# Two-layer graph network on one core: layer 1's edge weights made turned, with the bias in ACT's copy, and one bank for the segment sums

## The chip, the cores and the metric

One core of one Trainium2 chip runs the whole program. The metric is the device time of one execution in microseconds (us).

## The reference

Two message-passing layers over 12500 nodes and 200000 edges with 128 features, all in float32; the edges are sorted by their target `dst`.

```python
h = maximum(layernorm(x), 0)
agg = segment_sum(h[src], dst)                                # layer 0
x = x + agg @ W_rel.T + b_rel + h @ W_root.T
h = maximum(layernorm(x), 0)
w = silu(edge_attr_50 @ We1 + be1) @ We2 + be2                # layer 1: one weight row per edge
agg = segment_sum(h[src] * w, dst)
x = x + silu(agg @ Wn1 + bn1) @ Wn2 + bn2
```

## The kernel before

The edges are cut into 391 blocks of 512 (four tiles of 128 edges), the blocks into 23 iterations of 17, and an iteration into six groups of three blocks (the last has two). Each layer is a loop over the iterations, after a setup that works out `h` and turns it, four transposes to a bank (L359). Because edges are sorted, the targets of a group lie in one window of 128 nodes, so that a segment sum is a product of the block's rows with a one-hot of 128 columns (`one_hot`, L711; it compares `dst_rel` with a counting row `iota_ps` in PSUM).

Every engine runs its own program, and semaphores order them:

- POOL (`gather`, L320) fetches the source rows, 128 rows an instruction, four instructions a block, into `rows`, which holds 17 blocks. Before a group it waits on `s_seg` until the segment sum of the same group one iteration back is done.
- PE, in layer 1, goes through the blocks in an order written out by hand. At block u it issues the hidden layer of block u + 2 (`edge_hidden`, L410, one product of 512 columns), the edge weights of block u + 1 (`edge_weights`, L416, four products of 128 columns), waits for the messages of block u, and issues their segment sum (`segment_sum`, L370, four products). The profile counts two matmul instructions for each float32 product. Once an iteration it adds a node update (L424, L430) for 512 nodes whose sums are complete.
- ACT applies silu to the hidden layer (`edge_silu`, L578) and issues the loads of edge attributes (`load_ef`, L572) and the stores of results (L564).
- DVE adds the bias to the edge weights in PSUM (`edge_bias`, L817), multiplies them with the gathered rows in place (`message`, L825), and in the second block of each group adds the finished sum of the group before to `agg` (`add_window`, L723) and makes the next one-hot.
- SP loads the indices and the rows of the node update.

The edge weights come out of PE with edges on partitions, `hidden` being the stationary operand:

```python
for t in range(TB):
    mm = pe.matmul(ew_ps[u % 2][:, t * D:(t + 1) * D], hidden[:, u % 2, t * P:(t + 1) * P],
                   we2_sb[:, :], start=True, stop=True)
```

PSUM has eight banks: `iota_ps`, two for segment sums (by the group's parity), two for hidden layers, two for edge weights and one for the node update. Layer 0 has the same gathers, one-hots and sums, without edge weights.

Of the kernel before, what the change touches and what calls it, by code (L numbers as in the profile page):

```python
# [7 lines left out]
ALU = mybir.AluOpType  # L8
# [3 lines left out]
P = 128  # L12
N_NODES = 12500
N_EDGES = 200000
D = 128
D_EDGE = 50
EPS = 1e-5
TB = 4
# [22 lines left out]
def build(nc, x, src_cols, dst_cols, dst_blocks, ef_blocks, w_rel_t, w_root_t, b_rel, we1, be1, we2, be2,  # L41
# [12 lines left out]
    with ExitStack() as ctx:  # L54
# [36 lines left out]
        wn1_sb, wn2_sb = sb("wn1_sb", [D, D]), sb("wn2_sb", [D, D])  # L91
        be1_col, bn1_col = sb("be1_col", [D, 1]), sb("bn1_col", [D, 1])
        b_rel_all, be2_all, bn2_all = sb("b_rel_all", [P, D]), sb("be2_all", [P, D]), sb("bn2_all", [P, D])

# [17 lines left out]
        def work_sets(k):  # L112
# [13 lines left out]
        node_t, node_o = [node, hid_ps[0], ew_ps[0]], [node, *seg]  # L126

# [3 lines left out]
                 *(s.rearrange("p (t f) -> p t f", t=TB) for s in (hT[0], aggT[0]))]  # L131
        h_turn = [*hid_ps, *ew_ps, seg[0]]
        assert LATE <= 3
# [13 lines left out]
        s_onehot = sem("s_onehot")  # L147
        s_bn, s_recip, s_add = sem("s_bn"), sem("s_recip"), sem("s_add")
        s_stats, s_std, s_shift, s_h = sem("s_stats"), sem("s_std"), sem("s_shift"), sem("s_h")
        s_ef = [sem("s_ef_a"), sem("s_ef_b")]  # L150
        s_hid, s_silu, s_ew, s_msg = sem("s_hid_done"), sem("s_silu"), sem("s_ew_done"), sem("s_msg")

        s_nx, s_nT, s_nbias = sem("s_nx"), sem("s_nT"), sem("s_nbias")
# [63 lines left out]
        def _(sp):  # L217
# [18 lines left out]
            for dst, w in ((w_rel_sb, w_rel_t), (w_root_sb, w_root_t), (we1_sb, we1), (we2_sb, we2),  # L236
                           (wn1_sb, wn1), (wn2_sb, wn2), (be1_col, be1), (bn1_col, bn1)):
                sp.dma_start(dst[:, :], w).then_inc(s_wts, 16)
            for dst, b in ((b_rel_all, b_rel), (be2_all, be2), (bn2_all, bn2)):
                sp.dma_start(dst[:, :], b.to_broadcast([P, D])).then_inc(s_wts, 16)  # L240
# [104 lines left out]
        def _(pe):  # L345
            pe.sem_inc(s_seg[0], G)
            pe.sem_inc(s_seg[1], G)
            for r in range(H_SETS):
                pe.sem_inc(s_hstore[r], 16)
                pe.sem_inc(s_hcopy[r], 1)  # L350
# [14 lines left out]

            def segment_sum(layer, u):
                g, k = u // GB, u % GB
                last = u == blocks_of(g)[-1]
                for t in range(TB):
                    mm = pe.matmul(seg[g % 2][:, 0:P], rows[:, u, t, :], onehot[:, g % 2, k * TB + t, :],  # L370
                                   start=(k == 0 and t == 0), stop=(last and t == TB - 1))
                if last:
                    mm.then_inc(s_seg[layer], 1)
# [12 lines left out]
            with pe.Fori(0, passes) as p:  # L386
                for g in range(G):
                    pe.wait_ge(s_onehot, p * (N_SUMS + 1) + (g + 1))
                    for u in blocks_of(g):
                        pe.wait_ge(s_h, p * U + (u + 1))  # L390
                        segment_sum(0, u)
                with pe.Fori(1, ITERS) as it:
                    i = p * ITERS + it
                    steps = node_update0(p * (ITERS - 1) + it - 1, 0)
                    for g in range(G):
                        if g in steps:
                            steps[g]()
                        pe.wait_ge(s_onehot, i * G + p + (g + 1))
                        pe.wait_ge(s_rows[0][g], landed(i, g))
                        for u in blocks_of(g):  # L400
                            segment_sum(0, u)
            hold(pe, s_acc[0], passes * N_SUMS + 1)
            with pe.Fori(0, n_late) as j:
                side_by_side([node_update0(passes * (ITERS - 1) + j * LATE + r, r) for r in range(LATE)])

            def edge_hidden(i, u):
                g, k = u // GB, u % GB
                if k == 0:
                    pe.wait_ge(s_ef[g % 2], i * (8 * G) + 16 * (g // 2 + 1))
                pe.matmul(hid_ps[u % 2][:, :], we1_sb[:, :], ef[g % 2][:, k, :], start=True, stop=True  # L410
                          ).then_inc(s_hid, 1)
# [22 lines left out]

            edge_hidden(0, 0)
            edge_hidden(0, 1)
            edge_weights(0, 0)
            with pe.Fori(0, passes) as p:
                with pe.Fori(0, ITERS) as it:
                    i = p * ITERS + it  # L440
                    steps = node_update1(loop_group(it), i, 0, i * G + 1)
                    for u in range(U):
                        if u in steps:
                            steps[u]()
                        if u + 2 < U:
                            edge_hidden(i, u + 2)
                            edge_weights(i, u + 1)
                        elif u + 1 < U:
                            edge_weights(i, u + 1)
                            edge_hidden(i + 1, u + 2 - U)  # L450
                        else:
                            edge_hidden(i + 1, u + 2 - U)
                        pe.wait_ge(s_msg, i * U + (u + 1))
                        segment_sum(1, u)
                        if u + 1 == U:
                            edge_weights(i + 1, 0)
            hold(pe, s_silu, passes * ITERS * U + 2)
            with pe.Fori(0, n_late) as j:
# [5 lines left out]
        def _(act):  # L464
# [111 lines left out]
            def edge_silu(i, u):  # L576
                act.wait_ge(s_hid, i * U + (u + 1))
                nc.scalar.activation(hidden[:, u % 2, :], hid_ps[u % 2][:, :], ACT.Silu,  # L578
                                     bias=be1_col[:, :]).then_inc(s_silu, 1)

            load_ef(0, 0)
            load_ef(0, 1)
            with act.Fori(0, passes) as p:
# [10 lines left out]
            edge_silu(passes * ITERS, 0)  # L594
            edge_silu(passes * ITERS, 1)
            hold(act, s_ew, passes * ITERS * U + 1)
            for b in range(2):
# [7 lines left out]
        def _(dve):  # L605
# [112 lines left out]
            def add_window(layer, i, it, g):  # L718
# [3 lines left out]
                dve.wait_ge(s_seg[layer], summed(i, g))  # L722
                v.tensor_tensor(window, seg[g % 2][:, 0:P], window, ALU.add).then_inc(s_acc[layer], 1)  # L723

# [113 lines left out]
            def edge_blocks(i, it, first):  # L838
                steps = node_update1(i, 0, i + 1)
                edge_bias(i, 0)  # L840
                for u in range(U):
                    g, k = u // GB, u % GB
                    message(i, u)
                    if k == 1:
                        if g > 0:
                            add_window(1, i, it, g - 1)
                        elif not first:
                            add_window(1, i - 1, it - 1, G - 1)
                        one_hot(it + (g + 1) // G, (g + 1) % G)
                    if u + 1 < U:  # L850
                        edge_bias(i, u + 1)
                    if u in steps:
                        steps[u]()
# [54 lines left out]
```

## Time and profile before

| | |
|---|---|
| median of 3 runs | 4831.68 us (4816.43 to 4837.42) |
| the profiled execution | 4849.66 us, span 4847.9 us |
| mean granted TensorE clock | 0.665 |
| PE, DVE, ACT, POOL busy | 50%, 26%, 10%, 61% of the span |

A busy share is an average over the whole span, in which setup, layer 0 (to about 2420 us) and layer 1 follow each other. "remote" as the releaser of a wait means that the trace names no instruction that ended it; "issue" means that the engine waited for nothing that the profile shows. A granted clock of 1.0 is the higher of TensorE's two levels, 0.5 the lower. PEld are weight loads, which overlap the products.

### The profile page before, as it was taken

The page shows a single profiled execution, that of the slowest core. Times are in us where ns is not written, and L with a number is a line of the kernel's source. Part 1 is how long each engine was busy: PE and PEld are TensorE (multiplying, and loading weights), DVE is VectorE, ACT ScalarE, POOL GpSimd, SP SyncE. Part 2 cuts the span into 40 slices and gives each one's busy share as a digit, 9 for nine tenths or more (in the row PEclk, how much of TensorE's full clock was granted, in tenths as well). Part 3 has the DMA queues.
Part 4 walks back from the last instruction along what each step waited for, and adds up shares of the span by engine and source line. Part 5 has one row for each costly group of instructions (what it writes and reads, how often), then busy time and mean ns, then how long its engine had stood idle before and what let it go on. Part 6 is the DMA issues. An engine that isn't in the chain of part 4 may idle for free.

```text
span 4847.9 us, 35780 instructions
## 1 busy us (share of the span) xinstructions
PE 2418.4 (50%) x10938; PEld 1841.8 (38%) x10938; DVE 1276.0 (26%) x2181; ACT 479.4 (10%) x842; POOL 2970.8 (61%) x3135
## 2 busy tenths in 40 slices
PE   1332323232323232322447677777666777767667
PEld 0322322232222222222334445555454555544545
DVE  2511111111111111111323333333333333333334
ACT  3400000000000000000101111111111111111111
POOL 5366666666666666666465656666656666656662
PEclk9755556555656565655667767777767777767777
DMA  5222222222221222222222222222222222222222
GB/s 135 61 53 52 55 53 56 54 53 53 56 54 51 56 55 54 51 56 55 62 59 61 65 62 64 65 69 64 65 61 64 65 67 66 64 61 64 64 63 59
DMA packets 230579, 296.77 MB, mean 61 GB/s; under 512 B 68580, under 2 KB 160278, under 8 KB 230433
## 3 DMA queue, kind: packets, MB, share of 16 engines
q0 software_dynamic: 100096, 205.20, 16.8%
q10 hardware_dynamic: 61378, 60.59, 4.6%
q1 hardware_dynamic: 69086, 30.79, 2.4%
q8 instruction: 6, 0.10, 0.0%
q14 instruction: 13, 0.10, 0.0%
HBM read 269.87 MB, written 26.48 MB: 61 GB/s over the span
## 4 chain that ended last, share of the span: by engine, by line
another core or an unknown queue 44%; PE 26%; issue 17%; DVE 10%; DVEq 2%; ACT 1%; POOL 0%; DMA 0%; ACTq 0%; SPq 0%; POOLq 0%
PE seg_a L370 7%; PE seg_b L370 5%; PE ew_a L416 4%; PE ew_b L416 3%; DVE onehot L711 3%; PE hid_b L410 3%; PE hid_a L410 2%; DVE ew_a L817 2%; DVE rows L825 2%; DVE ew_b L817 1%; DVEq L719 1%; PE node L430 0%; DVE e_stats L625 0%; PE node L381 0%
## 5 line engine op out<-in xcount | busy, mean ns | idle before, releaser
L320 POOL DMA_INDIRECT rows<-h_rows,idx x3060 | 2905.5, 950 | 1783.2 <-issue 952.2
L370 PE MATMUL seg_a<-onehot,rows 128*128 128x128 f32 x3312 | 662.9, 358 | 1136.9 <-DVE onehot L711 445.2
L370 PEld LDWEIGHTS seg_a<-onehot,rows 128*128 128x128 f32 x3312 | 601.9, 268 | 1221.4 <-issue 934.2
L370 PE MATMUL seg_b<-onehot,rows 128*128 128x128 f32 x2944 | 572.5, 340 | 809.3 <-issue 576.9
L370 PEld LDWEIGHTS seg_b<-onehot,rows 128*128 128x128 f32 x2944 | 504.8, 249 | 855.7 <-issue 659.9
L711 DVE TENSOR_TENSOR onehot<-iota_ps,dst_rel 128x1536 f32<-128x1536 f32 (+1 forms) x278 | 461.3, 1659 | 1.0 <-DVE dst_rel L699 0.6
L817 DVE TENSOR_TENSOR ew_a<-ew_a,be_all 128x512 f32<-128x512 f32 x207 | 144.6, 699 | 1044.7 <-remote 703.2
L416 PE MATMUL ew_b<-we_sb,hidden 128*128 128x128 f32 x1472 | 289.3, 357 | 224.6 <-ACT hidden L578 177.1
L416 PEld LDWEIGHTS ew_b<-we_sb,hidden 128*128 128x128 f32 x1472 | 245.2, 252 | 406.5 <-ACT hidden L578 210.3
L416 PEld LDWEIGHTS ew_a<-we_sb,hidden 128*128 128x128 f32 x1664 | 268.6, 245 | 246.3 <-issue 169.0
L416 PE MATMUL ew_a<-we_sb,hidden 128*128 128x128 f32 x1664 | 310.8, 345 | 81.4 <-ACT hidden L578 55.2
L723 DVE TENSOR_TENSOR agg<-seg_a,agg 128x128 f32 x138 | 40.3, 292 | 963.2 <-remote 883.0
L723 DVE TENSOR_TENSOR agg<-seg_b,agg 128x128 f32 x138 | 40.1, 290 | 866.1 <-remote 787.0
L817 DVE TENSOR_TENSOR ew_b<-ew_b,be_all 128x512 f32<-128x512 f32 x184 | 128.2, 697 | 508.1 <-remote 199.7
L578 ACT ACTIVATE hidden<-hid_a,be_col 128x512 f32<-128x512 f32 x208 | 142.9, 687 | 1106.9 <-remote 522.7
L578 ACT ACTIVATE hidden<-hid_b,be_col 128x512 f32<-128x512 f32 x185 | 126.9, 686 | 961.1 <-remote 486.7
L410 PE MATMUL hid_a<-ef_a,we_sb 50*128 50x512 f32 x278 | 196.9, 795 | 20.5 <-DMA ef_a<-ef_blocks 20.5
L410 PE MATMUL hid_b<-node_work,we_sb 50*128 50x512 f32 x230 | 173.1, 841 | 0.0
L825 DVE TENSOR_TENSOR rows<-ew_a,rows 128x512 f32<-128x512 f32 x207 | 143.2, 692 | 22.7 <-DMA rows<-h_rows,idx 13.2
L825 DVE TENSOR_TENSOR rows<-ew_b,rows 128x512 f32<-128x512 f32 x184 | 127.0, 690 | 7.9
L511 ACT ACTIVATE n_std<-n_mv,eps 128x4 f32<-128x4 f32 x25 | 7.4, 297 | 1041.4 <-issue 673.7
L523 ACT ACTIVATE hT<-agg 128x512 f32 x23 | 14.5, 629 | 851.3 <-DMA y_rows<-ys 845.7
(122 smaller groups left out, 1148.4 us busy)
## 6 DMA issues: line engine op xcount, KB each, us to landing
rows<-h_rows,idx POOLq DMA_INDIRECT x3060
ef_a<-ef_blocks ACTq DMA_DIRECT2D x70, 300.0 KB
node_work<-ef_blocks ACTq DMA_DIRECT2D x47, 300.0 KB
xs<-x SPq DMA_DIRECT2D x40, 256.0 KB
ys<-y_rows SPq DMA_DIRECT2D x26, 256.0 KB
out<-xs ACTq DMA_DIRECT2D x26, 256.0 KB
y_rows<-ys ACTq DMA_DIRECT2D x25, 256.0 KB
h_rows<-node_work ACTq DMA_DIRECT2D x23, 256.0 KB
```

The lines of the kernel that those rows point to most:

```text
L320: pool.indirect_dma_start(out=rows[:, u, t, :], out_offset=None, in_=table, in_offset=bass.IndirectOffsetOnAxis(ap=idx[:, j:j + 1], axis=0 ...
L370: mm = pe.matmul(seg[g % 2][:, 0:P], rows[:, u, t, :], onehot[:, g % 2, k * TB + t, :], start=(k == 0 and t == 0), stop=(last and t == TB ...
L410: pe.matmul(hid_ps[u % 2][:, :], we1_sb[:, :], ef[g % 2][:, k, :], start=True, stop=True).then_inc(s_hid, 1)
L416: mm = pe.matmul(ew_ps[u % 2][:, t * D:(t + 1) * D], hidden[:, u % 2, t * P:(t + 1) * P], we2_sb[:, :], start=True, stop=True)
L511: nc.scalar.activation(n_std[:, r, :], n_mv[:, r, :, 1], ACT.Sqrt, bias=eps[:, :]).then_inc(s_nstd, 1)
L523: nc.scalar.activation(hT[r], h_table[:, bass.ds(g * BLOCK, BLOCK)], ACT.Copy)
L578: nc.scalar.activation(hidden[:, u % 2, :], hid_ps[u % 2][:, :], ACT.Silu, bias=be1_col[:, :]).then_inc(s_silu, 1)
L711: return v.tensor_tensor(onehot[:, g % 2, 0:tiles, :], iota_ps[:, 0:P].unsqueeze(1).to_broadcast([P, tiles, P]), dst_rel[:, bass.ds(it * U ...
L719: base = dve.value_load(base_row[0:1, bass.ds(it * G + g, 1)], min_val=0, max_val=BASE_MAX)
L723: v.tensor_tensor(window, seg[g % 2][:, 0:P], window, ALU.add).then_inc(s_acc[layer], 1)
L817: v.tensor_tensor(ew, ew, be2_all[:, :].unsqueeze(1).to_broadcast([P, TB, D]), ALU.add).then_inc(s_add, 1)
L825: v.tensor_tensor(rows[:, u, :, :], ew, rows[:, u, :, :], ALU.mult).then_inc(s_msg, 1)
```

## The change

In layer 1 the edge weights of a block are made in one product of 512 columns with `we2_sb` as the stationary operand, so that features lie on partitions ("turned"). It writes over the block's hidden layer in PSUM. ACT copies it to SBUF (`weights`, which lies in `agg[0]`, free in layer 1) and adds the bias, now one value a partition. Four PE transposes bring it back to edges on partitions, in `ew_ps`. DVE's `edge_bias` is gone.

On PE, block u now stands for the hidden layer of u + 2, the product of u + 1, the transposes of u and the segment sum of u - 1. There are three hidden banks and one bank for layer 1's sums; `add_window` of a group comes behind the first message of the next group in place of the second, and PE waits for it ahead of the next group's first sum. ACT works on silu of block u + 1 and then on the copy of block u. Layer 0 keeps two banks, the second now being an edge weight bank. The title that the change came with also names a counting row of the one-hot in PSUM; the diff has no line of it.

```diff
-        seg = [bank("seg_a"), bank("seg_b")]
-        hid_ps, ew_ps = [bank("hid_a"), bank("hid_b")], [bank("ew_a"), bank("ew_b")]
+        seg_ps = bank("seg")
+        hid_ps = [bank("hid_a"), bank("hid_b"), bank("hid_c")]
+        ew_ps = [bank("ew_a"), bank("ew_b")]
         node = bank("node")
+        seg = [[seg_ps, ew_ps[0]], [seg_ps, seg_ps]]
+        weights = agg[0][:, 0:2 * BLOCK].rearrange("p (b e) -> p b e", e=BLOCK)
...
-            def segment_sum(layer, u):
+            def segment_sum(layer, i, u):
                 g, k = u // GB, u % GB
+                if layer == 1 and k == 0:
+                    pe.wait_ge(s_acc[1], i * G + (g + 1))
...
-            def edge_hidden(i, u):
+            def edge_hidden(i, u, freed):
                 g, k = u // GB, u % GB
+                if freed is not None:
+                    hold(pe, s_weights, freed + 1)
...
             def edge_weights(i, u):
                 pe.wait_ge(s_silu, i * U + (u + 1))
+                pe.matmul(hid_ps[u % 3][:, :], we2_sb[:, :], hidden[:, u % 2, :], start=True, stop=True
+                          ).then_inc(s_ew_t, 1)
+
+            def edge_turned(i, u):
+                pe.wait_ge(s_weights, i * U + (u + 2))
                 for t in range(TB):
-                    mm = pe.matmul(ew_ps[u % 2][:, t * D:(t + 1) * D], hidden[:, u % 2, t * P:(t + 1) * P],
-                                   we2_sb[:, :], start=True, stop=True)
-                mm.then_inc(s_ew, 1)
+                    tr = pe.transpose(ew_ps[u % 2][:, t * P:(t + 1) * P], weights[:, u % 2, t * P:(t + 1) * P],
+                                      ident[:, :])
+                tr.then_inc(s_ew, 1)
...
                         if u + 2 < U:
-                            edge_hidden(i, u + 2)
+                            edge_hidden(i, u + 2, i * U + u)
                             edge_weights(i, u + 1)
+                            edge_turned(i, u)
...
-                        pe.wait_ge(s_msg, i * U + (u + 1))
-                        segment_sum(1, u)
+                        if u > 0:
+                            summed_block(u - 1)
+                    summed_block(U - 1)
...
+            def edge_weights(i, u):
+                act.wait_ge(s_ew_t, i * U + (u + 1))
+                nc.scalar.activation(weights[:, u % 2, :], hid_ps[u % 3][:, :], ACT.Identity,
+                                     bias=be2_col[:, :]).then_inc(s_weights, 1)
...
                     for u in range(U):
-                        edge_silu(i, u)
                         g = u // GB
                         if u == blocks_of(g)[-1]:
                             load_ef(it + (g + 2) // G, (g + 2) % G)
+                        if u + 1 < U:
+                            edge_silu(i, u + 1)
+                        else:
+                            edge_silu(i + 1, 0)
+                        edge_weights(i, u)
...
-            def edge_bias(i, u):
+            def message(i, u):
                 dve.wait_ge(s_ew, i * U + (u + 1))
-                ew = ew_ps[u % 2][:, :].rearrange("p (t f) -> p t f", t=TB)
-                v.tensor_tensor(ew, ew, be2_all[:, :].unsqueeze(1).to_broadcast([P, TB, D]),
-                                ALU.add).then_inc(s_add, 1)
-
-            def message(i, u):
-                dve.wait_ge(s_add, i * U + (u + 1))
...
                     message(i, u)
-                    if k == 1:
+                    if k == 0:
                         if g > 0:
                             add_window(1, i, it, g - 1)
                         elif not first:
                             add_window(1, i - 1, it - 1, G - 1)
+                    if k == 1:
                         one_hot(it + (g + 1) // G, (g + 1) % G)
-                    if u + 1 < U:
-                        edge_bias(i, u + 1)
```

## Rows read from the trace of the kernel before

**Rows 1.** Windows: length, busy time by engine (instructions), granted clock, DMA share, GB/s.
```profile
2475.00:4777.00 2302.00, 1615.83 (x6915) 1151.80 (x6916) 782.72 (x1052) 294.98 (x417) 1414.80 (x1496) 0.71 0.25 65
3480.00:3585.00 105.00, 75.10 (x317) 53.89 (x316) 35.68 (x48) 13.43 (x19) 64.32 (x68) 0.70 0.25 64
4787.00:4815.00 28.00, 27.31 (x154) 19.57 (x152) 17.39 (x23) 5.04 (x8) 0.00 (x0) 0.94 0.11 29
```

**Rows 2.** Timeline of POOL, one iteration: gathers with longer idle time before them.
```profile
3526.73 0.95 POOL L320 DMA_INDIRECT rows<-h_rows,idx  x1 [8.12 <-PE seg_a L370]
...
3544.57 0.95 POOL L320 DMA_INDIRECT rows<-h_rows,idx  x1 [3.14 <-remote]
...
3562.60 0.94 POOL L320 DMA_INDIRECT rows<-h_rows,idx  x1 [3.32 <-remote]
...
3580.58 0.95 POOL L320 DMA_INDIRECT rows<-h_rows,idx  x1 [3.28 <-remote]
...
3582.75 0.95 POOL L320 DMA_INDIRECT rows<-h_rows,idx  x1 [1.22 <-issue]
...
3599.22 0.94 POOL L320 DMA_INDIRECT rows<-h_rows,idx  x1 [3.01 <-remote]
...
3631.96 0.94 POOL L320 DMA_INDIRECT rows<-h_rows,idx  x1 [8.04 <-PE seg_a L370]
```

**Rows 3.** Timeline of all engines from one stop of POOL to the next.
```profile
3543.74 0.70 DVE L817 TENSOR_TENSOR ew_a<-ew_a,be_all 128x512 f32<-128x512 f32 x1 [7.14 <-PE ew_b L416]
...
3545.22 2.08 PE L370 MATMUL seg_a<-onehot,rows 128*128 128x128 f32 x8 [1.52 <-DVE rows L825]
...
3548.93 2.07 PE L410 MATMUL hid_b<-node_work,we_sb 50*128 50x512 f32 x2
...
3550.93 2.08 PE L416 MATMUL ew_a<-we_sb,hidden 128*128 128x128 f32 x8
3551.04 0.69 ACT L578 ACTIVATE hidden<-hid_b,be_col 128x512 f32<-128x512 f32 x1 [6.48 <-PE hid_b L410]
...
3552.80 1.91 PE L370 MATMUL seg_a<-onehot,rows 128*128 128x128 f32 x8
...
3554.64 1.12 PE L410 MATMUL hid_a<-node_work,we_sb 50*128 50x512 f32 x2
...
3555.69 1.16 PE L416 MATMUL ew_b<-we_sb,hidden 128*128 128x128 f32 x8
...
3557.67 1.12 PE L410 MATMUL hid_b<-node_work,we_sb 50*128 50x512 f32 x2
...
3558.72 1.16 PE L416 MATMUL ew_a<-we_sb,hidden 128*128 128x128 f32 x8
3561.77 0.70 DVE L817 TENSOR_TENSOR ew_b<-ew_b,be_all 128x512 f32<-128x512 f32 x1 [7.30 <-remote]
3561.91 0.69 ACT L578 ACTIVATE hidden<-hid_b,be_col 128x512 f32<-128x512 f32 x1 [3.77 <-remote]
```

**Rows 4.** Timeline of the last stretch, behind the last gather.
```profile
4794.09 1.12 PE L410 MATMUL hid_b<-ef_a,we_sb 50*128 50x512 f32 x2
...
4795.15 1.16 PE L416 MATMUL ew_a<-we_sb,hidden 128*128 128x128 f32 x8
...
4796.14 1.06 PE L370 MATMUL seg_b<-onehot,rows 128*128 128x128 f32 x8
...
4797.13 1.12 PE L410 MATMUL hid_a<-ef_a,we_sb 50*128 50x512 f32 x2
...
4798.29 0.69 ACT L578 ACTIVATE hidden<-hid_a,be_col 128x512 f32<-128x512 f32 x1 [2.35 <-PE hid_a L410]
```

**Rows 5.** Groups by line, whole span, ACT.
```profile
L489 ACT ACTIVATE agg<-seg_a 128x512 f32 x5 | 3.0, 597 | 4.1 <-PE seg_a L359 4.1
```

**Rows 6.** Timeline of setup, PE: transposes of one bank.
```profile
142.72 1.12 PE L359 MATMUL seg_a<-ident,node_work 128*128 128x128 f32 x4 [0.42 <-ACT node_work L478]
```

**Rows 7.** Windows: a stretch of setup in which PE only transposes.
```profile
100.00:145.00 45.00, 20.09 (x72) 12.88 (x72) 31.27 (x175) 39.53 (x98) 0.00 (x0) 1.00 0.66 187
```

More of the change, by code:

```diff
@@ L151, in build @@
         s_hid, s_silu, s_ew, s_msg = sem("s_hid_done"), sem("s_silu"), sem("s_ew_done"), sem("s_msg")
+        s_ew_t, s_weights = sem("s_ew_turned"), sem("s_weights")
         s_nx, s_nT, s_nbias = sem("s_nx"), sem("s_nT"), sem("s_nbias")
@@ L236, in _ @@
             for dst, w in ((w_rel_sb, w_rel_t), (w_root_sb, w_root_t), (we1_sb, we1), (we2_sb, we2),
-                           (wn1_sb, wn1), (wn2_sb, wn2), (be1_col, be1), (bn1_col, bn1)):
+                           (wn1_sb, wn1), (wn2_sb, wn2), (be1_col, be1), (be2_col, be2), (bn1_col, bn1)):
                 sp.dma_start(dst[:, :], w).then_inc(s_wts, 16)
-            for dst, b in ((b_rel_all, b_rel), (be2_all, be2), (bn2_all, bn2)):
+            for dst, b in ((b_rel_all, b_rel), (bn2_all, bn2)):
                 sp.dma_start(dst[:, :], b.to_broadcast([P, D])).then_inc(s_wts, 16)
@@ L347, in _ @@
             pe.sem_inc(s_seg[1], G)
+            pe.sem_inc(s_weights, 1)
             for r in range(H_SETS):
@@ L364, in _ @@
             pe.wait_ge(s_wts, 16 * N_WTS)
-            def segment_sum(layer, u):
+            def segment_sum(layer, i, u):
                 g, k = u // GB, u % GB
+                if layer == 1 and k == 0:
+                    pe.wait_ge(s_acc[1], i * G + (g + 1))
                 last = u == blocks_of(g)[-1]
                 for t in range(TB):
-                    mm = pe.matmul(seg[g % 2][:, 0:P], rows[:, u, t, :], onehot[:, g % 2, k * TB + t, :],
+                    mm = pe.matmul(seg[layer][g % 2][:, 0:P], rows[:, u, t, :], onehot[:, g % 2, k * TB + t, :],
                                    start=(k == 0 and t == 0), stop=(last and t == TB - 1))
@@ L404, in _ @@
                 side_by_side([node_update0(passes * (ITERS - 1) + j * LATE + r, r) for r in range(LATE)])
-            def edge_hidden(i, u):
+            def edge_hidden(i, u, freed):
                 g, k = u // GB, u % GB
+                if freed is not None:
+                    hold(pe, s_weights, freed + 1)
                 if k == 0:
                     pe.wait_ge(s_ef[g % 2], i * (8 * G) + 16 * (g // 2 + 1))
-                pe.matmul(hid_ps[u % 2][:, :], we1_sb[:, :], ef[g % 2][:, k, :], start=True, stop=True
+                pe.matmul(hid_ps[u % 3][:, :], we1_sb[:, :], ef[g % 2][:, k, :], start=True, stop=True
                           ).then_inc(s_hid, 1)
@@ L433, in node_update1 @@
                 return {4: hidden_layer, 7: product}
-            edge_hidden(0, 0)
-            edge_hidden(0, 1)
+            edge_hidden(0, 0, None)
+            edge_hidden(0, 1, None)
             edge_weights(0, 0)
@@ L441, in _, with summed_block @@
                     steps = node_update1(loop_group(it), i, 0, i * G + 1)
+                    def summed_block(u):
+                        pe.wait_ge(s_msg, i * U + (u + 1))
+                        segment_sum(1, i, u)
                     for u in range(U):
@@ L445, in _ @@
                         if u + 2 < U:
-                            edge_hidden(i, u + 2)
+                            edge_hidden(i, u + 2, i * U + u)
                             edge_weights(i, u + 1)
+                            edge_turned(i, u)
                         elif u + 1 < U:
                             edge_weights(i, u + 1)
-                            edge_hidden(i + 1, u + 2 - U)
-                        else:
-                            edge_hidden(i + 1, u + 2 - U)
-                        pe.wait_ge(s_msg, i * U + (u + 1))
-                        segment_sum(1, u)
-                        if u + 1 == U:
+                            edge_hidden(i + 1, 0, i * U + (u + 1))
+                            edge_turned(i, u)
+                        else:
+                            edge_hidden(i + 1, 1, i * U + (u + 1))
+                            edge_turned(i, u)
                             edge_weights(i + 1, 0)
+                        if u > 0:
+                            summed_block(u - 1)
+                    summed_block(U - 1)
+            hold(pe, s_weights, passes * ITERS * U + 2)
             hold(pe, s_silu, passes * ITERS * U + 2)
@@ L577, in edge_silu @@
                 act.wait_ge(s_hid, i * U + (u + 1))
-                nc.scalar.activation(hidden[:, u % 2, :], hid_ps[u % 2][:, :], ACT.Silu,
+                nc.scalar.activation(hidden[:, u % 2, :], hid_ps[u % 3][:, :], ACT.Silu,
                                      bias=be1_col[:, :]).then_inc(s_silu, 1)
+            def edge_weights(i, u):
+                act.wait_ge(s_ew_t, i * U + (u + 1))
+                nc.scalar.activation(weights[:, u % 2, :], hid_ps[u % 3][:, :], ACT.Identity,
+                                     bias=be2_col[:, :]).then_inc(s_weights, 1)
             load_ef(0, 0)
             load_ef(0, 1)
+            edge_silu(0, 0)
             with act.Fori(0, passes) as p:
@@ L591, in _ @@
                             load_ef(it + (g + 2) // G, (g + 2) % G)
+                        if u + 1 < U:
[3 more added lines that the diff above has]
+                        edge_weights(i, u)
                         if u in steps:
                             steps[u]()
-            edge_silu(passes * ITERS, 0)
             edge_silu(passes * ITERS, 1)
-            hold(act, s_ew, passes * ITERS * U + 1)
+            edge_weights(passes * ITERS, 0)
+            hold(act, s_ew, passes * ITERS * U)
             for b in range(2):
@@ L722, in add_window @@
                 dve.wait_ge(s_seg[layer], summed(i, g))
-                v.tensor_tensor(window, seg[g % 2][:, 0:P], window, ALU.add).then_inc(s_acc[layer], 1)
+                v.tensor_tensor(window, seg[layer][g % 2][:, 0:P], window, ALU.add).then_inc(s_acc[layer], 1)
             def edge_stats(p, u):
```

17 lines of the change are left out of this document (8 added, 9 removed).

## The prediction

> **What bounds the kernel now.** The page's shares, in the table above, say only that no engine is full over the whole span, so I went to the stretch that the change touches. In the windows view 22 iterations of layer 1 (1496 gathers, 68 each) take 2302 us, 104.6 us each; in 105 us PE is busy 75.1, DVE 35.7, ACT 13.4, at a mean granted clock of 0.70 [rows 1]. The reader is to see that DVE and ACT cannot be the bound by work.
>
> Next, POOL's own timeline over one iteration [rows 2]. The twelve gathers of a group run from 3544.57 to 3559.28 (3562.60 less the gap of 3.32), and the last takes 0.95: one every 1.25 us, 0.30 of it idle. 68 of them are 85.0 us. The rest are gaps, 3.14, 3.32, 3.28, 1.22, 3.01 and 8.04 us, less the 0.30 that lies between any two: 20.2 us. The sum is 105.2, and 3526.73 to 3631.96 is 105.23. So the iteration is POOL's issue plus the waits of `gather` for `s_seg`, for a segment sum one iteration back. The most that any change of layer 1 can take from an iteration is these 20 us.
>
> Then what ends those waits [rows 3]. POOL gathers from 3544.57 on, and for a time PE's results arrive at once: `hid_b` ends at 3551.00, and ACT starts on it at 3551.04. From about 3556 on they don't. PE issues `ew_b` at 3555.69, `hid_b` at 3557.67 and has no more to issue from 3559.88; yet DVE starts on `ew_b` at 3561.77 and ACT on `hid_b` at 3561.91, both "remote", both after POOL's twelve gathers have ended at 3559.28. At 3562.60 POOL goes on. Such a gap of about 3 us stands at four group ends of the iteration [rows 2]. In the last stretch no gather runs, the granted clock is 0.94 [rows 1], and `hid_a`, from 4797.13 on and 1.12 long, is taken up by ACT at 4798.29 [rows 4]; a block there costs PE 3.04 us and nothing is late. I therefore read layer 1 as a lock: POOL issues a group (15 us); some 11 us, or some 30 matmul instructions, after it began, PE's completions stop arriving; they arrive together about 2.5 us after POOL falls idle (3559.28 to 3561.77); that completes the sum for which POOL waits. So 18 us pass per group of three blocks, 3 of them idle on POOL. Which path of the chip is behind it these rows don't say.
>
> The Trainium skill (SBUF — State Buffer, section Who interferes with whom) says that PE never waits on anyone and that DMA does not contend with a compute engine. The trace disagrees: 7.30 and 3.77 us of waiting stand in front of two issued products while gathers run. By the page's rule those waits would be plain dependencies, and the time would be that of the fast rival below, 4757 us.
>
> **The change part by part.** *Removed: DVE's bias add* (`edge_bias`, L817), 0.70 us a block [rows 3]. DVE is busy a third of the iteration, so by itself this is worth nothing, except where it comes first behind a release: from 3543.74 to 3545.22 bias and multiply run, and PE stands for 1.52 us. *Added: ACT's `edge_weights`*, one 128x512 pass a block. A pass with a function takes 0.69 us [rows 3], a plain copy from PSUM 0.597 [rows 5]; I take 0.69. ACT goes from 13.4 to 13.4 + 17 x 0.69 = 25 of 105 us: hidden (uncovered, 12 us an iteration). Behind a release, one pass of ACT or DVE (0.7) stands before PE's next piece in place of two (1.4), since up to five pieces of a block's work (hidden, product, transposes, sum, next hidden) can be issued without a late result, against four before.
>
> *PE: four products become one 512-wide product.* The nearest row is the hidden layer, also 512 columns: 2.0 us at the lower level (3548.93 to 3550.93), 1.05 at the higher (4794.09 to 4795.15); the four products take 1.87 and 1.0 [rows 3, 4]. So +0.13 and +0.05. *PE: four transposes added.* Layer 1 has none, but setup does: four take 1.12 us alone [rows 6]. In a stream the end of one overlaps the next, as with the sums (1.91 us long, 1.84 from start to start at 3552.80), and a lone run shows its start too, so I take 0.9. The granted clock reads 1.00 there [rows 7]; products take about half as long at the higher level as at the lower, so the bounds are 0.45 and 1.1, and I take 0.9 at both levels, as the row has it. A block on PE goes from 2.0 + 1.87 + 1.84 = 5.7 to 6.75 us at the lower level and from 3.04 to 4.0 at the higher. With 3.8 or 2.0 us of node products (one 512-wide, four narrow) an iteration of PE work goes from 101 to 119 us, or from 54 to 70.
>
> Does that fit into the lock? Of the 18 us between two releases, 0.75 go to the first ACT or DVE pass; then PE runs at the lower level for about 9.25 us (before, 3545.22 to 3554.6): 1.37 blocks; then at the higher, half a block (2 us) on time and five pieces, 1.25 blocks, in 5 us. That is 17 us for 3.1 blocks, and three are needed. Before, issue ended 16.1 us behind the release (3543.74 to 3559.88). So it fits with about one microsecond to spare, and the iteration keeps its 105 us, give or take one.
>
> *The tail* hides nothing: 17 blocks without gathers at the higher level, +1.0 each, +17 us (bounds 8 and 20).
>
> *One bank for the sums, window added a block earlier.* PE's first product of a group now waits for `add_window` of the group before, with all later pieces queued behind it. The nearest row for the addition is DVE's pass of 512 columns, 0.70 us [rows 3], and it has a quarter of the columns; three PE pieces (4.9 us) lie between: hidden, except behind a release, where it adds about 0.3 us or cuts the batch by a piece. I charge 0.5 us an iteration, 11 in all; bounds 0 and 1.5 (five releases). *`summed_block` one block later* moves all sums alike, and POOL is 17 blocks ahead; it is paid once, some 4 us. *The holds on `s_weights`, the third hidden bank, `load_ef` on ACT's queue, the bias as a column on SP's* issue the same number of DMAs from the same queues: nothing. `iota_ps`, the counting row in PSUM, is in both kernels: nothing.
>
> Sum: 17 + 11 + 4 = +32 us. The profiled execution took 4849.66 us (span 4847.9), 0.37% over the median of 4831.68; I add to the median: 4864 us.
>
> **The rivals.** *PE falls short (slower).* 75.1 us less 3 of node work is 4.24 us a block, 45% of the way from 3.04 to 5.7; at the same mix it becomes 5.24, or 92 us of 105 with the node work. If a piece misses its release, POOL's gap grows by a multiply and a sum, 0.7 + 1.9 us; in two to four of five cycles that is 5 to 9 us an iteration, 110 to 200 us: 4950 to 5050. It decides as soon as the microsecond of slack is gone. Chance 0.20.
>
> *The clock stays at the lower level (much slower).* Then an iteration is PE's 119 us: 14 x 22 + 17 = +325, 5157. For it: the transposes in setup are slow where the grant reads 1.00 [rows 6, 7]. Against it: products, which reach the higher level in every cycle now, still make up most of a block. Chance 0.08. The Trainium skill (TensorE: Matmul & The Clock Gate, Part 4: PE-mode transpose) says that the full clock does not engage for transposes; it speaks for this case, and no row here shows transposes among products.
>
> *The gaps shrink (faster).* With a shorter chain behind each release and 16 matmul instructions a block in place of 18, PE finishes the sum earlier. POOL still pays five releases of about 2.9 us: 85.9 + 14.5 = 100.4 us, 22 x -4.2 + 17 = -75, 4757. It decides where the gap of 8.04 us falls to about 3. Against it: the other gaps follow POOL's own stop and not PE's work. Chance 0.22.
>
> *The change does nothing that POOL sees*, and the transposes run at twice the rate in the tail: 0 to +15, 4840. For it: the gaps' likeness. Chance 0.12.
>
> **How the numbers follow.** The lock as summed has 0.38; its own range is 4835 to 4900. One half percent, about what a measurement of this kernel can tell from none, is 24 us: 4808 to 4856. Of the lock 0.13 lies inside, of "nothing" all 0.12: same 0.25. Slower: 0.25 of the lock + 0.20 + 0.08 = 0.53, of which 0.05 goes to faster, for the 0.7 us behind each of 110 releases (77 us) if they are gained while the lock holds: slower 0.48, faster 0.27. The range 4740 to 5050 leaves out the lower clock and the edges of two other cases, under 0.2.
>
> **What would show it.** Right: POOL's gaps of about 3 us once a group stay, iterations of 104 to 107 us; DVE's bias line is gone and ACT has a second pass of 0.69; PE is busy 90 us or more of 105; the tail behind the last gather is some 17 us longer. Wrong: gaps of 5 us or more in most groups (PE short), a granted clock near 0.5 (lower level), groups without a gap (faster). If PE's results arrive on time while gathers run, the lock was not what I took it for.

## The result, and the profile after

The changed kernel takes 4788.05 us (median of 6 runs, 4773.69 to 4804.17) against 4834.55 for the kernel before on the same chip: a ratio of 0.9906 (95% interval 0.9877 to 0.9935), faster by 0.94%. Beside the later experiments it measured 0.992 (0.9891 to 0.9948). The prediction said 4864, most likely slower; the time lies in its wide range (4740 to 5050), on the other side of no change.

Windows of the changed kernel: layer 1 up to its last gather, one iteration, the tail. Columns as in [rows 1].
```profile
2470.00:4713.00 2243.00, 1699.82 (x6180) 976.42 (x6180) 525.96 (x680) 507.40 (x768) 1412.87 (x1496) 0.78 0.25 66
3393.61:3495.01 101.40, 77.93 (x283) 44.90 (x281) 23.96 (x31) 23.20 (x36) 64.26 (x68) 0.80 0.25 67
4713.00:4775.00 62.00, 55.55 (x271) 33.89 (x270) 25.51 (x35) 21.46 (x32) 0.36 (x1) 0.99 0.19 54
```
The tail of the kernel before, same view:
```profile
4777.00:4848.00 71.00, 59.47 (x308) 42.82 (x308) 36.51 (x51) 12.95 (x19) 0.23 (x1) 0.84 0.17 48
```
The 1496 gathers take 2243 us in place of 2302 [rows 1], and the tail 62 in place of 71 at a granted clock of 0.99 in place of 0.84. The two spans differ by 73 us: 59 in these iterations, 9 in the tail, 5 ahead of them. (These executions lie at opposite ends of their kernels' runs; the medians differ by 46.5.) DVE is busy 24.0 us an iteration in place of 35.7, ACT 23.2 in place of 13.4, as the parts had it; PE 77.9 in place of 75.1, at 0.80 in place of 0.70.

POOL's timeline over that iteration, the gathers with idle time ahead of them, which answers to [rows 2]:
```profile
3393.61 0.95 POOL L324 DMA_INDIRECT rows<-h_rows,idx  x1 [2.74 <-PE seg L377]
...
3411.50 0.94 POOL L324 DMA_INDIRECT rows<-h_rows,idx  x1 [3.19 <-remote]
...
3429.37 0.94 POOL L324 DMA_INDIRECT rows<-h_rows,idx  x1 [3.18 <-remote]
...
3447.24 0.94 POOL L324 DMA_INDIRECT rows<-h_rows,idx  x1 [3.17 <-remote]
...
3449.41 0.94 POOL L324 DMA_INDIRECT rows<-h_rows,idx  x1 [1.23 <-issue]
...
3482.47 0.95 POOL L324 DMA_INDIRECT rows<-h_rows,idx  x1 [4.63 <-remote]
...
3495.01 0.94 POOL L324 DMA_INDIRECT rows<-h_rows,idx  x1 [2.85 <-PE seg L377]
```
The lock of the prediction is still there: five stops an iteration, most ended by a late result ("remote"). The first three are as before. What went is the gap of 8.04 us: in its place stand 4.63 and 2.85, behind 3.01 before. 17 of 20 steady iterations last 101.0 to 102.1 us (first gather to first gather); before, 17 of 20 lasted 104.8 to 105.5, and three 101.7 to 102.0. So the kernel before knew the shorter iteration too; the changed one falls into it nearly always (its other three last 103.8 to 106.3).

The timeline of the kernel before shows what was in the 8.04 us. POOL's 20 gathers end at 3623.92:
```profile
3609.36 1.12 PE L410 MATMUL hid_b<-node_work,we_sb 50*128 50x512 f32 x2
...
3619.84 0.69 ACT L578 ACTIVATE hidden<-hid_b,be_col 128x512 f32<-128x512 f32 x1 [13.28 <-remote]
...
3622.97 0.94 POOL L320 DMA_INDIRECT rows<-h_rows,idx  x1 [0.30 <-issue]
...
3627.62 0.70 DVE L817 TENSOR_TENSOR ew_a<-ew_a,be_all 128x512 f32<-128x512 f32 x1 [15.97 <-remote]
...
3628.36 0.69 DVE L825 TENSOR_TENSOR rows<-ew_a,rows 128x512 f32<-128x512 f32 x1
...
3629.11 2.08 PE L370 MATMUL seg_a<-onehot,rows 128*128 128x128 f32 x8 [6.45 <-DVE rows L825]
```
The release comes 3.70 us after POOL's end (3627.62); then bias, multiply and the segment sum itself run, 4.3 us, with POOL standing. In the changed kernel the stop of 4.63 us ends by a release alone: the sum had been issued. One result of this stretch did not wait for POOL's stop: `hid_b` is out at 3610.48, and ACT takes it up 9.4 us later, at 3619.84, while POOL gathers on.

Blocks of the changed kernel on PE, at the higher and the lower level (timeline; the first fence lies behind the last gather):
```profile
4719.93 1.12 PE L419 MATMUL hid_b<-ef_a,we_sb 50*128 50x512 f32 x2
...
4723.37 1.12 PE L419 MATMUL hid_c<-ef_a,we_sb 50*128 50x512 f32 x2
4724.42 1.12 PE L424 MATMUL hid_b<-hidden,we_sb 128*128 128x512 f32 x2
...
4725.39 0.60 PE L430 MATMUL ew_a<-ident,agg 128*128 128x128 f32 x4
...
4725.82 1.06 PE L377 MATMUL seg<-onehot,rows 128*128 128x128 f32 x8
...
4726.72 1.06 PE L444 MATMUL node<-wn_sb,hT 128*128 128x128 f32 x8
```
```profile
3448.96 2.07 PE L419 MATMUL hid_b<-node_work,we_sb 50*128 50x512 f32 x2
...
3450.97 2.07 PE L424 MATMUL hid_a<-hidden,we_sb 128*128 128x512 f32 x2
...
3452.83 1.06 PE L430 MATMUL ew_a<-ident,agg 128*128 128x128 f32 x4
...
3453.69 1.91 PE L377 MATMUL seg<-onehot,rows 128*128 128x128 f32 x8
...
3455.39 1.62 PE L424 MATMUL hid_b<-hidden,we_sb 128*128 128x512 f32 x2
```
From one hidden layer to the next a block takes 3.44 us at the higher level (4719.93 to 4723.37) against 3.04 [rows 4], and from start to end 6.4 at the lower (3448.96 to 3455.39) against 5.7. The four transposes take 0.43 and 0.86 from their start to that of the sum. The tail's 14 blocks pay some 6 us; it is shorter all the same, because PE stays at the higher level and stands less (6.5 us idle in place of 11.5).

### The profile page after: what moved, and what is told of

It is laid out like the page before. It is cut to its first block, busy times and chain, and to the rows that moved or that the text cites. A ratio compares the mean times of both kernels' runs of the same rounds, so it can differ in the third digit from the quotient of the medians.

```text
span 4774.7 us, 34714 instructions
## 1 busy us (share of the span) xinstructions
PE 2496.3 (52%) x10150; PEld 1646.9 (34%) x10150; DVE 1005.3 (21%) x1790; ACT 704.4 (15%) x1212; POOL 2967.1 (62%) x3135
## 4 chain that ended last, share of the span: by engine, by line
another core or an unknown queue 44%; PE 28%; issue 17%; DVE 6%; DVEq 2%; ACT 1%; POOL 0%; DMA 0%; ACTq 0%; SPq 0%; POOLq 0%
PE seg L377 10%; PE hid_b L419 3%; PE hid_a L424 3%; DVE onehot L744 3%; PE ew_a L377 2%; PE hid_c L424 2%; PE ew_b L430 2%; PE hid_b L424 2%; PE ew_a L430 1%; DVEq L752 1%; PE hid_a L419 1%; PE hid_c L419 1%; DVE agg L756 1%; DVE e_stats L658 1%
## 5 line engine op out<-in xcount | busy, mean ns | idle before, releaser
L377 PE MATMUL seg<-onehot,rows 128*128 128x128 f32 x4784 | 884.3, 340 | 1347.0 <-DVE onehot L744 523.8
L377 PEld LDWEIGHTS seg<-onehot,rows 128*128 128x128 f32 x4784 | 802.1, 250 | 1460.5 <-issue 1038.9
L377 PE MATMUL ew_a<-onehot,rows 128*128 128x128 f32 x1472 | 289.0, 324 | 574.3 <-issue 529.2
L377 PEld LDWEIGHTS ew_a<-onehot,rows 128*128 128x128 f32 x1472 | 246.6, 235 | 570.5 <-issue 566.5
L424 PE MATMUL hid_c<-hidden,we_sb 128*128 128x512 f32 x230 | 149.4, 735 | 161.6 <-ACT hidden L601 160.4
L424 PE MATMUL hid_a<-hidden,we_sb 128*128 128x512 f32 x278 | 219.6, 882 | 0.0
L424 PE MATMUL hid_b<-hidden,we_sb 128*128 128x512 f32 x276 | 178.8, 734 | 37.4 <-ACT hidden L601 37.4
L430 PEld LDWEIGHTS ew_a<-ident,agg 128*128 128x128 f32 x828 | 127.8, 170 | 159.4 <-issue 157.0
L430 PE MATMUL ew_a<-ident,agg 128*128 128x128 f32 x828 | 156.6, 323 | 2.8 <-issue 2.8
L430 PE MATMUL ew_b<-ident,agg 128*128 128x128 f32 x736 | 132.9, 311 | 0.9 <-issue 0.9
```

The source lines that it names most:

```text
L377: mm = pe.matmul(seg[layer][g % 2][:, 0:P], rows[:, u, t, :], onehot[:, g % 2, k * TB + t, :], start=(k == 0 and t == 0), stop=(last and t ...
L424: pe.matmul(hid_ps[u % 3][:, :], we2_sb[:, :], hidden[:, u % 2, :], start=True, stop=True).then_inc(s_ew_t, 1)
L430: tr = pe.transpose(ew_ps[u % 2][:, t * P:(t + 1) * P], weights[:, u % 2, t * P:(t + 1) * P], ident[:, :])
```

## The experiments

Ratios are to the kernel before, run beside each, with 95% intervals. The runs lie on four chips (e1 to e4 on one, e5 to e8 on another, e9 to e12 on a third, r13 to r16 on a fourth), on which the kernel before takes 4805 to 4841 us; a comparison across chips is one of ratios. Three theories of the gain were put up first: *chain* (one DVE pass less behind a release), *count* (fewer matmul instructions a block), *order* (the later sum, with the third hidden bank, lets PE go on while a result is late).

**One part alone.** *e1*, before without the bias pass (its result lacks the bias):
```diff
-                edge_bias(i, 0)
...
-                dve.wait_ge(s_add, i * U + (u + 1))
+                dve.wait_ge(s_ew, i * U + (u + 1))
```


> The kernel before, with DVE's bias pass left out (the weights lack be2). Nothing else moves: PE still issues 18 matmul instructions a block. Three theories of why the changed kernel's iterations of layer 1 last 101.4 us in place of 105.2. Chain: the 0.7 us of the bias pass stood between a release of late results and PE's next piece; then this kernel gains what the changed one gained or more: iterations of 101 to 102 us, 4750 to 4790 us. Count: PE's results are held back after about as many matmul instructions as before, and only 16 in place of 18 a block help; then nothing: 105 us, 4820 to 4845. Order: the segment sum one block later and the third hidden bank let PE go on while a result is late; then nothing either, 4820 to 4845.

Measured 1.0047 (1.0019 to 1.0074): no gain, a small loss. *Chain* as the whole gain falls. Gaps of 9 us became more frequent: many iterations have two.

*e5*, before with the sum one block later:
```diff
+                            if u > 0:
+                                pe.wait_ge(s_msg, i * U + u)
                             edge_weights(i, u + 1)
...
-                        pe.wait_ge(s_msg, i * U + (u + 1))
-                        segment_sum(1, u)
+                        if u > 0:
+                            segment_sum(1, u - 1)
```


> The kernel before, with the segment sum of block u - 1 in step u as in the changed kernel, and nothing else of the change (PE waits for the message of u - 1 ahead of the products that write over its weights). Order: this alone brings what the change brought, one percent or more below before, gaps of 3 us in place of 8. Work or count: the 18 matmul instructions and their time stay, so the time of before stays within half a percent.

1.0232 (1.0205 to 1.0259): the later sum alone loses, which no theory had. It has no third hidden bank, and PE waits for a message ahead of its products, so *order* as a whole isn't refuted by it. Typical iterations have three gaps of 3 us and then one of 14 to 19.

**One part undone.** *e2*, the changed kernel with the sum in its old step:
```diff
-                        if u > 0:
-                            summed_block(u - 1)
-                    summed_block(U - 1)
+                        summed_block(u)
```


> The changed kernel with PE's segment sum of block u back in step u, as before; the rest of the change stays. Order: the gain is lost, PE waits in every step for ACT, its own transposes and DVE's multiply in a row: iterations of 105 us or more, 4835 to 4950. Count or chain: the 101.4 us an iteration stay, 4780 to 4800.

1.0829 (1.0769 to 1.0888), more than *order* had. The turned product cannot do without the later sum.

*e4* and *e12*, the changed kernel with the bias on DVE; *e7*, the changed kernel beside them:
```diff
-                nc.scalar.activation(weights[:, u % 2, :], hid_ps[u % 3][:, :], ACT.Identity,
-                                     bias=be2_col[:, :]).then_inc(s_weights, 1)
+                nc.scalar.activation(weights[:, u % 2, :], hid_ps[u % 3][:, :], ACT.Identity).then_inc(s_weights, 1)
...
+                    edge_bias(i, u)
                     message(i, u)
```


> The changed kernel with the bias taken out of ACT's copy and added by DVE in PSUM as before (one 0.7 us pass a block ahead of the multiply). Chain: most of the gain is lost, iterations of 104 to 106 us, 4820 to 4850. Count or order: the pass is hidden, 4780 to 4800, and the tail shows at most some 1 us.

> The changed kernel with the bias on DVE once more, on another chip it may be: if the bias on ACT is worth nothing, or costs, 0.983 to 0.988 of before again, every iteration between 100.4 and 101.1 us; if the first measurement was its chip's, 0.991 like the changed kernel.

> The changed kernel itself, beside these runs: 0.9906 of before, as measured. With the bias on DVE it measured 0.985 of before; if that 0.5 percent is real and not another chip's, this one stands clearly above that.

0.9851 (0.9812 to 0.9891), again 0.9875 (0.9837 to 0.9913), against 0.9906 and 0.992. The bias in ACT's copy brings nothing; with the pass back on DVE the kernel is, if anything, faster: in e4 all 20 steady iterations last 100.4 to 101.1 us, near the 100.4 that the prediction's rival had worked out for five stops. In e12 it is 16 of 20 (100.3 to 101.0), and four last 102.6 to 104.2. That ACT's form is slower isn't shown: e12's interval overlaps, and neither ran beside the changed kernel.

**More and less work for PE.** *e3* issues each transpose twice; *e8* puts two products of 8 columns ahead of them, *e6* leaves the transposes out (its result is wrong):
```diff
-                for t in range(TB):
+                for t in (*range(TB), *range(TB)):
```
```diff
+                for _ in range(2):
+                    pe.matmul(ew_ps[u % 2][:, 0:8], ident[:, :], weights[:, u % 2, 0:8], start=True, stop=True)
```


> The changed kernel with each of a block's four transposes issued twice into the same place: 20 matmul instructions a block in place of 16, and 0.45 us more of PE at the higher clock, 0.9 at the lower. Count: 51 to 60 instructions no longer hold three blocks, results miss releases, gaps of 5 to 9 us become the rule: iterations of 105 us or more, 4860 to 5000. Chain or order: there is slack in PE's work, only the 14 blocks of the tail pay, 6 us: 4790 to 4800.

> The changed kernel with two float32 products of 8 columns ahead of a block's transposes, into the place that these write over: 4 matmul instructions more a block, as with the transposes issued twice, but almost no columns. Count: the same as with those, 1.2 percent over the changed kernel, gaps of 9 us. Work: PE's time hardly grows, the time of the changed kernel stays within 0.4 percent.

> The changed kernel without its four transposes (12 matmul instructions a block in place of 16; DVE, behind ACT's copy, multiplies with what stands in PSUM, so the weights are wrong). Work or count: PE has room in every cycle, POOL's five stops shrink to 2.9 us each, iterations of 100.4 us, and the tail is 14 x 0.45 us shorter: 4750 to 4760; fewer than five stops if four blocks fit into a cycle, then below 4720. Order alone: no less than the changed kernel's time less the 6 us of the tail.

e3 1.0031 (1.0007 to 1.0055), e8 1.0253 (1.0222 to 1.0283), e6 1.0045 (1.0026 to 1.0064). More instructions cost, and those with almost no columns cost more than whole transposes; but fewer cost as well. PE's rows in the two tails, e8's and then e3's, show that the 8-column products save it hardly any time:
```profile
4894.85 0.51 PE L430 MATMUL ew_b<-agg,ident 128*128 128x8 f32 x4
...
4895.22 0.63 PE L432 MATMUL ew_b<-ident,agg 128*128 128x128 f32 x4
...
4895.69 1.06 PE L377 MATMUL seg<-onehot,rows 128*128 128x128 f32 x8
```
```profile
4802.09 1.04 PE L430 MATMUL ew_a<-ident,agg 128*128 128x128 f32 x8
...
4802.96 1.06 PE L377 MATMUL seg<-onehot,rows 128*128 128x128 f32 x8
```
Up to the sum, e8 takes 0.84 us and e3 0.87, against 0.43 in the changed kernel; the expectation that PE's time would hardly grow in e8 was wrong. With nearly the same time added, e8 loses far more than e3, and e6, with less, loses too. No theory that adds up PE's work gives that. POOL's timeline shows where it goes. In e6:
```profile
3628.80 0.94 POOL L324 DMA_INDIRECT rows<-h_rows,idx  x1 [3.44 <-PE seg L377]
...
3644.52 0.94 POOL L324 DMA_INDIRECT rows<-h_rows,idx  x1 [1.00 <-issue]
...
3668.66 0.95 POOL L324 DMA_INDIRECT rows<-h_rows,idx  x1 [9.44 <-PE seg L377]
...
3686.54 0.95 POOL L324 DMA_INDIRECT rows<-h_rows,idx  x1 [3.19 <-remote]
```
and in e8:
```profile
3423.67 0.94 POOL L324 DMA_INDIRECT rows<-h_rows,idx  x1 [3.10 <-remote]
...
3461.49 0.94 POOL L324 DMA_INDIRECT rows<-h_rows,idx  x1 [13.15 <-PE seg L377]
```
In e6 PE has a sum ready early, POOL goes past a group's end with a stop of 1.00 us, issues another twelve gathers, and then stands for 9.44. In these three kernels a long gap follows a run in which POOL went past a group's end. That gave the next theory, *release*: PE's late results come through when POOL's transfers run dry, so a stop that is skipped is paid for later, at more than its price. "Come through when" can't mean "only when": ACT's `hid_b` at 3619.84, above, came late but while POOL gathered.

**Making POOL stop.** *e9*, *e10* and *e11* are before, changed, and changed with the bias on DVE, each with a wait on POOL:
```diff
                             ).then_inc(s_rows[layer][g], 16)
+                    if layer == 1:
+                        hold(pool, s_rows[layer][g], landed(i, g))
```


> The kernel before, with one wait more on POOL in layer 1: behind each group's gathers it waits until they have landed. In before POOL passes one group end of six without a stop, gathers on for 24.7 us, and pays a gap of 8.0 us afterwards. Release (PE's late results come through only when POOL's transfers run dry, so a stop that is skipped is paid for later): the long run is cut in two, one more gap of 2 to 3 us, the gap of 8.0 falls to 3, iterations of 101 to 103 us, 0.98 to 0.99 of before. No release (the stop itself lets nothing through): each group end costs at least what it did, the skipped one 1.5 to 2 us more: 1.005 to 1.01.

> The changed kernel with the same wait on POOL. Release: the run of 30.6 us, with a gap of 4.6 behind it, becomes two of 15 with gaps of 2 to 3 us each, and the iterations with a gap of 9.4 go: 99 to 101.5 us, 0.985 to 0.992 of before, no longer spread between 101 and 106. No release: 1.5 to 2 us more an iteration, 0.998.

> The changed kernel with the bias on DVE and the wait on POOL. Release: 99 to 100.5 us an iteration, 0.98 to 0.985 of before. No release: 0.99.

0.9765 (0.973 to 0.98), 0.9742 (0.9706 to 0.9777), 0.9743 (0.9706 to 0.978). A wait that only holds up the engine that sets the iteration makes before 2.3% faster and the changed kernel 1.7% (0.9742 for 0.991), more than *release* expected. The second figure goes across chips. Windows of e10, then its POOL timeline:
```profile
2461.00:4652.00 2191.00, 1714.49 (x6221) 987.84 (x6221) 529.09 (x683) 512.80 (x772) 1410.99 (x1496) 0.79 0.26 68
4652.00:4671.40 19.40, 12.24 (x68) 8.27 (x67) 8.73 (x13) 4.70 (x7) 0.25 (x1) 0.98 0.32 91
```
```profile
2877.80 0.94 POOL L324 DMA_INDIRECT rows<-h_rows,idx  x1 [2.51 <-issue]
...
2894.90 0.94 POOL L324 DMA_INDIRECT rows<-h_rows,idx  x1 [2.43 <-issue]
...
2912.05 0.94 POOL L324 DMA_INDIRECT rows<-h_rows,idx  x1 [2.46 <-issue]
...
2930.05 0.94 POOL L324 DMA_INDIRECT rows<-h_rows,idx  x1 [2.41 <-issue]
...
2947.15 0.94 POOL L324 DMA_INDIRECT rows<-h_rows,idx  x1 [2.41 <-issue]
...
2959.71 0.94 POOL L324 DMA_INDIRECT rows<-h_rows,idx  x1 [2.88 <-issue]
```
Six stops of 2.4 to 2.9 us stand in place of five of 2.9 to 4.6, and the iteration (from 2860.61 on) lasts 99.1 us. And the tail is 19.4 us in place of 62: PE keeps up with POOL and has 68 matmul instructions left, not 271. These 43 us, of the 103 between the two spans (4671.4 and 4774.7), no expectation had. Windows of e9:
```profile
2463.00:4672.00 2209.00, 1593.26 (x6927) 1140.65 (x6928) 788.60 (x1055) 293.85 (x418) 1414.10 (x1496) 0.73 0.26 67
4672.00:4698.00 26.00, 20.59 (x118) 15.42 (x118) 14.33 (x21) 5.36 (x8) 0.30 (x1) 0.89 0.32 88
```
With the wait the change is worth less. The intervals of the two ratios overlap, but both carry the spread of the kernel before; side by side, on one chip, e10 takes 4681.17 us and e9 4696.58, and five of e10's six times lie below all of e9's. That is 0.3% in place of 0.94%: about two thirds of the change's worth is gone once POOL stops at each group's end. e10 and e11, also side by side, agree within their spread (4681.17 and 4686.18): the place of the bias is worth nothing here.

The wait doesn't make PE's results punctual. In e9 a product is still taken up 8.3 us after its end (3577.13), behind POOL's stop at 3582.94:
```profile
3576.07 1.06 PE L418 MATMUL ew_a<-we_sb,hidden 128*128 128x128 f32 x8
...
3585.39 0.70 DVE L819 TENSOR_TENSOR ew_a<-ew_a,be_all 128x512 f32<-128x512 f32 x1 [8.51 <-remote]
```

**What the wait leaves of each part.** The same wait in e6 (*r15*), in e5 (*r16*) and in e2 (*r14*), and in the changed kernel behind every second group of layer 0 too (*r13*):
```diff
+                    if layer == 1 or g % 2 == 1:
+                        hold(pool, s_rows[layer][g], landed(i, g))
```


> The changed kernel without transposes (1.0045 of before) and with POOL's wait. If less PE work was slower only because POOL then ran past two group ends and paid a stop of 10 us: 99 us an iteration, 0.970 to 0.976 of before. If something in that kernel is slow by itself: clearly above 0.98.

> The kernel before with the later sum (1.0232 of before) and POOL's wait. If its 2.3 percent were skipped stops: as the kernel before with the wait, 0.973 to 0.98 of before. If the later sum has a price of its own: clearly above 0.985.

> The changed kernel with the segment sum of block u in step u (1.083 of before) and POOL's wait in layer 1. If the 8 percent were skipped stops: 0.975 to 0.985 of before. If the chain of product, ACT's copy, transposes, multiply and sum within one step is itself too long between two stops (three such chains a group, each some 6 us at the lower clock, in 18 us): gaps over 5 us stay, 1.03 or more.

> The changed kernel with POOL's wait behind every group of layer 1 and behind every second group of layer 0. Layer 0 stops by itself twice an iteration, 6.4 and 6.8 us, 97.5 us in all. If late results of PE set these stops too: three stops of 2.5 us, 85.9 + 7.5 = 93.4 us an iteration, 22 x 4.1 = 90 us less than with layer 1's wait alone: 0.955 to 0.96 of before. If they belong to layer 1's code: three more stops, 0.975 to 0.985.

r15 0.9696 (0.968 to 0.9713): less work is now no longer slower, as *release* has it. r16 0.9829 (0.9814 to 0.9843): the wait takes 4% off the later sum, too, but 0.6% over e9 stay, between what was expected of either; skipped stops were most of its loss, not all. r14 1.0715 (1.0692 to 1.0739): there the chain within a step is too long in any case. r13 0.9828 (0.9811 to 0.9845), worse than e10; in the range given for a hold of layer 1's own, but not for that reason. (r13 to r16 ran on another chip than e9 and e10.) Its stops in layer 0:
```profile
598.17 0.94 POOL L324 DMA_INDIRECT rows<-h_rows,idx  x1 [2.47 <-issue]
...
618.28 0.94 POOL L324 DMA_INDIRECT rows<-h_rows,idx  x1 [5.44 <-remote]
...
636.24 0.94 POOL L324 DMA_INDIRECT rows<-h_rows,idx  x1 [2.37 <-remote]
...
663.99 0.94 POOL L324 DMA_INDIRECT rows<-h_rows,idx  x1 [3.10 <-issue]
```
Layer 0 keeps its 98 us an iteration: one stop of 5.44 stays, so the wait there buys nothing. Layer 1 behind it has the same wait as e10, yet lost the short tail (62.6 us again, from 4704.68 on) and about half of the gain: 18 of 20 steady iterations last 101.3 to 102.4 us, and in most of them two or three of the stops are ended by late results again:
```profile
3507.44 0.94 POOL L324 DMA_INDIRECT rows<-h_rows,idx  x1 [3.17 <-remote]
...
3525.29 0.94 POOL L324 DMA_INDIRECT rows<-h_rows,idx  x1 [3.17 <-remote]
...
3561.24 0.94 POOL L324 DMA_INDIRECT rows<-h_rows,idx  x1 [2.52 <-issue]
```
So a stop at each group's end isn't enough by itself; why not isn't known.

## Why the prediction was wrong

- *The lock* was read rightly in the main. Stops of about 3 us ended by late results stay in the changed kernel, and in e9 and e10, with POOL alone held up, PE falls less far behind and the iterations get shorter. That PE's results come only behind POOL's stop holds for the group that the prediction read, not everywhere (3619.84, above).
- *"So it fits ..., and the iteration keeps its 105 us"* is the step that failed: the sum left the iterations as they were but for 0.5 us, and they gave 59 of the 73 us. It treated all gaps as one kind. Those of 3.1 us are a bare release; the one of 8.04 is a release of 3.70 and 4.3 us of DVE's and PE's work behind it, and [rows 2] said so: its releaser is a segment sum, the others' is "remote". In the changed kernel POOL passes another group's end, and 4.63 and 2.85 us stand for 3.01 and 8.04. The rival *the gaps shrink* named this gap and 100.4 us an iteration; measured were 101.4, and 100.4 to 101.1 in e4. The argument against it ("follow POOL's own stop and not PE's work") held for the other gaps only.
- *The transposes*, 0.9 us at both levels, were mis-sized at the higher: 0.43. Setup's lone run [rows 6] was a poor neighbour for a stream: it is 1.12 us long, the four in the stream 0.60, at grants that read 1.00 and 0.99. 0.45 stood as the lower bound. So PE was busy 77.9 us an iteration, not over 90.
- *The tail*, +17 us, came out at -9: 14 blocks (so many sets of transposes stand behind the last gather; the prediction counted 17) at +0.40 each, outweighed by a clock of 0.99 for 0.84 and 5 us less idle time on PE. What PE's lag and clock are at the last gather was not worked out at all.
- *The bias removed*: nothing by itself. Right in size (e1), and the 0.7 us that it was given behind a release did not appear as a gain. *ACT's pass*: hidden, right. *One bank, window added earlier*: an estimate of 0.5 us an iteration that no run here isolates, nor the 4 us for the later sum; the addition itself takes DVE 0.29 us.
- *The Trainium skill* (SBUF — State Buffer, section Who interferes with whom) would have it that PE waits on nobody and DMA contends with no engine. The rival that came nearest went by that rule, but the waits are more than plain dependencies: with nothing changed but POOL's gathers held up, e9 is 2.3% faster, and its tail 26 us in place of 71. The section speaks of SBUF's ports; whether a port delays PE's results no run here shows.

What path holds PE's results while gathers run is still open; every run on record has a granted clock from the profiler, and whether the profiler's own records take part in it was not tested. Open, too, is which part of the change moved the stop: neither the bias (e1, e4) nor the later sum alone (e5) does it, and the third bank was not tried by itself. So is what decides whether POOL goes past a group's end; the order of e3, e8 and e6 was not predicted by any theory here.

## What to carry to other kernels

Where two engines wait for each other, split each gap by its releaser and its timeline before calling it fixed: the part behind a late release is work that an edit can move. When taking work away makes such a kernel slower, look for a stop that is now skipped. Then try to make the stop regular: one wait on POOL gave the old kernel 2.3%, more than the whole rewrite of the edge weights (0.9%), and left 0.3% between the two versions. It is worth a try, not a rule: in r13 the same wait kept about half of its gain.

## What the runs showed of the hardware

- While POOL's gathers run on, many of PE's results arrive late, by 9.4 us at 3619.84; in the kernel before most come 2.5 to 3.7 us after POOL stops (3561.77 behind 3559.28 [rows 3], 3627.62 behind 3623.92). Waiting for the landing at each group's end (2.4 us) cuts the tail from 62 to 19 us in e10 and from 71 to 26 in e9, though not in r13 (62.6).
- Four transposes among float32 products take 0.43 us at a granted clock of 1.0 and 0.86 at 0.5 from start to start (0.60 and 1.06 with the end of the last), one record each where a float32 product leaves two; in setup four took 1.12 us at a grant that reads 1.00 [rows 6, 7]. With them in every block the clock still read 0.99 in the tail. The Trainium skill (TensorE: Matmul & The Clock Gate, Part 4: PE-mode transpose) says that the full clock does not engage for transposes; among products this trace shows no loss.
- Four more instructions of 8 columns a block (e8, two products) take PE 0.41 us in the tail, four of 128 columns (e3, transposes) 0.44. Against before, e8 is 2.5% slower and e3 0.3%: neither columns nor PE's time is what is paid for here.
